# Interleaving the score operands by fours, with half the stacking transfers, and issuing the turned maxima from ScalarE

## The chip, the cores and the metric

The kernel runs on one core of a Trainium2 chip. The metric is the time of one execution on the device in microseconds (us). The engines are TensorE (PE; PEld is its weight load), VectorE (DVE), ScalarE (ACT) and GpSimd (POOL). SyncE (SP) computes nothing: it issues transfers and waits.

## The reference, cut to what matters

A small vision tower on x of shape (4, 64, 128, 64): patches through a real Fourier transform and a linear map (4 batches of 1,024 tokens with 64 channels), a state-space mixer with a batch norm, and a block with attention and eight experts. The change touches the attention alone:

```python
h = _rmsnorm(x, ln1_w)
q = (h @ wq.T).reshape(Bx, Tx, NH, HD).transpose(0, 2, 1, 3)   # NH, NKV = 4, 2; HD = 16; Tx = 1024
k = (h @ wk.T).reshape(Bx, Tx, NKV, HD).transpose(0, 2, 1, 3)
v = (h @ wv.T).reshape(Bx, Tx, NKV, HD).transpose(0, 2, 1, 3)
q = q * cos + _rotate_half(q) * sin
k = k * cos + _rotate_half(k) * sin
k = jnp.repeat(k, NREP, axis=1)
v = jnp.repeat(v, NREP, axis=1)
scores = jnp.einsum('bhtd,bhsd->bhts', q, k) / jnp.sqrt(jnp.float32(HD))
scores = jnp.where(causal[None, None], scores, jnp.float32(-1e+30))
att = jax.nn.softmax(scores, axis=-1)
y = jnp.einsum('bhts,bhsd->bhtd', att, v).transpose(0, 2, 1, 3).reshape(Bx, Tx, Cx)
x = x + y @ wo.T
```

The expert stage that follows needs the tokens of all of this.

## The kernel before, in words

**Operands of the scores.** Queries and keys are split into a high part (rounded to float32r) and a low remainder, and stacked over partitions so that one product with 64 rows gives high·high + high·low + low·high and subtracts the row's maximum as well. QT[128, batch, 2, 1024] holds the queries: 64 partitions for each of the two key heads g, and the two query heads of a key head one behind the other in the free dimension. KT[128, batch, 1024] holds the keys. Within its 64 partitions a head has 16 of high, 16 of high, two rows for the negative maximum in two parts (rows 32 and 33, against ones in KT) and 16 of low. `stack_queries` (L345) issues twelve transfers for a batch, `stack_keys` (L376) six, each of 16 partitions by 4 KB; SyncE issues all 72 in the order batch 0's queries, batch 0's keys, batch 1's queries and keys, and so on, each group behind the splits (`rot_split`) that it needs. Behind them come the three loads of the experts' weights.

**Two passes over the scores.** A first pass (`max_slot` on TensorE, L1254, products L1287 with the causal mask's products L1282; `find_max` on VectorE, L957, reduction L968) finds each row's maximum in units over three banks. For each of eight (batch, half) pairs, `HALVES`, TensorE turns the finished maxima (L1264), ScalarE copies them into `placing` (`place_max`, L730), and SyncE moves them into QT (`maxima_to_queries`, L400, four transfers of 2 partitions by 2 KB). The second pass (`prob_unit`, L1291, products L1306) waits for them; ScalarE takes the exponential (L757), GpSimd masks the diagonal (L512), and `pv_group` (L1310, products L1322) multiplies with V, which carries ones for the denominator. ScalarE copies the result out (L728), SyncE moves the denominators (`denominators`, L409, four transfers), ScalarE inverts them (L690, L694) and GpSimd multiplies.

**What sets the order.** Each engine's program is written out in order and waits on semaphores. TensorE's is the hand-written string `ORDER`: "s" is a slot of the first pass, a turn or a step of the next stage, "p" a product of the second pass, "v" a step with V. It begins with 25 slots, 12 units of half 0, 6 of half 1, the turn of half 0 and 6 more units; then the first two "p". SyncE's single queue takes everything in this order: stacking, weights, maxima and denominators by step, the tokens' high and low parts for the experts (L434, L435), the routing weights. `ring_after` gives the step after which ScalarE runs `place_max`.

**The beginning.** GpSimd fills KT and QT with zeros (L469, L470) and two pairs of rows of KT with ones (L472, L473), and only then copies the edge of x as a pad for the second and the fourth load (L478). SyncE waits for the fills before it stacks.

Of the kernel before, what the change touches and what calls it, by code (L numbers as in the profile page):

```python
# [26 lines left out]
P = 128  # L27
# [39 lines left out]
HEAD_ORDER = [0, 2, 1, 3]  # L67


def max_units():  # L70

    units = []
    for tb, s0 in [(tb, 0) for tb in range(SBLK)] + [(tb, 4) for tb in range(4, SBLK)]:
        n = min(tb + 1 - s0, 4)
        if n < 3:
            units += [(tb, s0, n, (0, 1)), (tb, s0, n, (2, 3))]
        else:
            units += [(tb, s0, n, (h,)) for h in HEAD_ORDER]  # L80
    return units
# [63 lines left out]
def vit_tower(nc, x, tok_W, params_d, dft_d, rope_d, masks_d, w1_d, w3_d, w2_d, out):  # L145
# [12 lines left out]
    with ExitStack() as ctx:  # L158
# [196 lines left out]
        def _(sp):  # L355
# [44 lines left out]
            def maxima_to_queries(k):  # L400

                b, half = HALVES[k]
                sp.wait_ge(max_staged, k + 1)
                for h in range(HEADS):
                    r = CHAN * (h // 2) + 32
                    sp.dma_start(cut(QT[r:r + 2, b, h % 2, :], half).bitcast(F32),  # L406
                                 placing[2 * h:2 * h + 2, k % 2, :].bitcast(F32)).then_inc(max_placed[k % 2], 16)

            def denominators(k):  # L409
# [7 lines left out]
                for h in range(HEADS):  # L417
                    sp.dma_start(cut(rden, k % 2)[32 * h:32 * h + HD],
                                 cut(attn_o[b], half)[32 * h + HD:32 * h + 2 * HD]).then_inc(den_in[k % 2], 16)

            moves = [(-1, maxima_to_queries, 0)]
            for n in range(NSTEP):
                moves += [(n, maxima_to_queries, slot[1]) for slot in ring_after.get(n, []) if slot[0] == "turn" and slot[1]]
# [32 lines left out]
        def _(pool):  # L456
# [23 lines left out]

            pool.wait_ge(patches_ready, BATCH)
            flatV = V.rearrange("p b j g d -> p (b j g) d")
            pool.memset(flatV[:, :, HD:32], 1.0).then_inc(v_blank, 1)
# [30 lines left out]
            def split_weights():  # L514

                pool.wait_ge(moe_w_in, 32)
                pool.wait_ge(keys_in[BATCH - 1], 16 * 3 * KV)
# [45 lines left out]
        def _(act):  # L563
# [104 lines left out]
            def place_values(b):  # L668
# [4 lines left out]
                act.activation(V[:, b, :, :, 0:HD].rearrange("p j g d -> p (j g) d"),  # L673
# [14 lines left out]
            def denominators_log(k):  # L688
                act.wait_ge(den_in[k % 2], 16 * HEADS * (k // 2 + 1))
# [867 lines left out]
```

## Time and profile before

| | |
|---|---|
| median of three runs | 532.42 us (531.77 to 532.62) |
| the profiled execution | 534.54 us |
| its span in the profile | 532.8 us, 1.7 us lie around it |
| mean granted TensorE clock | 0.861 of full speed |
| TensorE busy | 423.2 us (79%) |
| VectorE busy | 272.0 us (51%) |
| ScalarE busy | 216.7 us (41%) |
| GpSimd busy | 117.2 us (22%) |
| DMA | 33.06 MB, mean 62 GB/s |

The busy time says how much an engine works over all stages, not which one a stage waits for; TensorE's includes work that is modelled as pipelined, so 79% is no measure of what is left. The chain of waits follows the span back from its last instruction, at each step to what released it. Idle time of an engine that is not in that chain costs nothing. The stages lie at: patches and mixer 0 to 109 us, norms, queries, keys and values to 147, attention to 337, experts to the end.

### The profile page before, as it was taken

Reading aid. Unit: us, or ns where it says so; the run is one execution under the profiler, and the core shown is the slowest. Engines: PE = TensorE matmul, PEld = TensorE weight load, DVE = VectorE, ACT = ScalarE, POOL = GpSimd, SP = SyncE. Lnnn points to the kernel's source line nnn. Section 1 sums busy time; section 2 is a strip of 40 time slices with the busy share of each in tenths; the row PEclk is TensorE's granted clock in tenths of the full one; section 3 lists DMA queues with packets and bytes.
Section 4 is the critical chain, followed back from the end, with each engine's and each line's share of the span. In section 5 each row is a group of like instructions: output and inputs, shape, how many; then the busy total and the mean of one; then the engine's idle time right before and its main releaser. Section 6 shows DMA issues by size and latency. Waiting matters only on the chain.

```text
span 532.8 us, 7185 instructions
## 1 busy us (share of the span) xinstructions
PE 423.2 (79%) x2702; PEld 214.2 (40%) x2702; DVE 272.0 (51%) x458; ACT 216.7 (41%) x335; POOL 117.2 (22%) x103
## 2 busy tenths in 40 slices
PE   3999675567964099998999896279598999999995
PEld 3655221132752044543454442044343544444442
DVE  0014736628554059676876580026549555555552
ACT  0026416076100043486575866162543334433431
POOL 9400000003300011020412073102323212222222
PEclk9999959679755569599989987679989999999998
DMA  8840002000656600000000000459170342400000
GB/s 300 337 160 1 0 0 80 1 1 3 104 94 104 151 2 10 2 11 11 2 12 2 11 4 16 95 138 234 27 159 10 81 95 69 110 0 11 12 0 21
DMA packets 13934, 33.06 MB, mean 62 GB/s; under 512 B 7548, under 2 KB 7804, under 8 KB 13388
## 3 DMA queue, kind: packets, MB, share of 16 engines
q1 hardware_dynamic: 9532, 30.63, 23.2%
q10 hardware_dynamic: 4368, 1.97, 1.3%
q8 instruction: 22, 0.36, 0.3%
q14 instruction: 12, 0.10, 0.1%
HBM read 21.32 MB, written 1.18 MB: 42 GB/s over the span
## 4 chain that ended last, share of the span: by engine, by line
PE 56%; DVE 13%; SPq 11%; ACT 10%; DMA 5%; issue 4%; POOLq 0%; POOL 0%; DVEq 0%; ACTq 0%
PE ps L1380 12%; PE ps L1410 10%; PE ps L1124 7%; PE ps L1322 6%; SPq L350 6%; PE ps L1118 5%; PE ps L1287 4%; PE ps L1306 4%; DVE work L1087 4%; SPq L380 3%; DMA QT<-placing 2%; ACT early L757 2%; PE ps L1422 2%; SPq L406 2%; PE ps L1264 2%
## 5 line engine op out<-in xcount | busy, mean ns | idle before, releaser
L968 DVE TENSOR_REDUCE small<-ps 128x1 f32<-128x512 f32 (+3 forms) x160 | 92.7, 632 | 66.3 <-PE ps L1287 65.0
L1087 DVE TENSOR_TENSOR work<-early,ps 128x512 f32<-128x512 f32 x96 | 65.7, 686 | 73.8 <-ACT early L791 44.0
L1380 PE MATMUL ps<-QT,KT 64*128 64x512 f32 x384 | 82.0, 437 | 24.0 <-DMA QT<-low 10.5
L757 ACT ACTIVATE early<-ps 128x1024 f32<-128x1024 f32 (+3 forms) x96 | 73.8, 809 | 64.5 <-PE ps L1306 63.8
L791 ACT ACTIVATE early<-ps 128x512 f32<-128x512 f32 x96 | 56.5, 598 | 100.3 <-PE ps L1380 95.0
L1306 PE MATMUL ps<-QT,KT 64*128 64x512 f32 (+3 forms) x192 | 49.2, 461 | 27.7 <-DMA QT<-placing 23.6
L1287 PE MATMUL ps<-KT,QT 64*128 64x512 f32 (+3 forms) x192 | 67.7, 479 | 3.6 <-DVE small L968 2.2
L1124 PE MATMUL ps<-work,params 128*128 128x512 f32 (+2 forms) x104 | 51.2, 696 | 18.7 <-DVE work L862 12.3
L1380 PEld LDWEIGHTS ps<-QT,KT 64*128 64x128 f32 x384 | 39.8, 190 | 63.8 <-issue 29.4
L1410 PE MATMUL ps<-work,early 128*64 128x512 f32 x256 | 63.7, 619 | 0.8 <-DVE work L1087 0.8
L553 POOL TENSOR_TENSOR work<-work 128x512 f32<-128x512 f32 x24 | 30.8, 1282 | 121.9 <-DVE work L1075 121.9
L512 POOL TENSOR_SCALAR_AFFINE_SELECT early<-early 128x512 f32<-128x512 f32 x32 | 20.4, 642 | 140.0 <-ACT early L757 140.0
L1306 PEld LDWEIGHTS ps<-QT,KT 64*128 64x128 f32 x192 | 24.2, 212 | 55.5 <-issue 26.1
L1322 PE MATMUL ps<-early 128*32 128x512 f32 (+3 forms) x384 | 45.3, 553 | 0.0
L1287 PEld LDWEIGHTS ps<-KT,QT 64*128 64x128 f32 x192 | 36.0, 234 | 16.7 <-DVE small L968 8.9
L1380 PE MATMUL ps<-QT,kparts 64*128 64x512 f32 x192 | 40.6, 402 | 0.0
L1075 DVE TENSOR_TENSOR work<-ps,early 128x512 f32<-128x512 f32 x32 | 22.1, 691 | 31.2 <-PE ps L1410 30.3
L1124 PEld LDWEIGHTS ps<-work,params 128*128 128x128 f32 (+2 forms) x104 | 16.6, 196 | 48.1 <-issue 19.3
L1282 PE MATMUL ps<-masks 64*128 64x128 bf16 (+1 forms) x192 | 30.9, 272 | 5.6 <-DMA KT<-kparts 4.1
L1118 PE MATMUL ps<-early,spec 64*64 64x256 f32 x512 | 31.6, 405 | 0.8 <-DVE spec L816 0.8
L1410 PEld LDWEIGHTS ps<-work,early 128*64 128x64 f32 x256 | 15.8, 138 | 31.8 <-issue 21.1
L1118 PEld LDWEIGHTS ps<-early,spec 64*64 64x64 f32 x512 | 19.8, 144 | 13.6 <-issue 5.4
(132 smaller groups left out, 400.0 us busy)
## 6 DMA issues: line engine op xcount, KB each, us to landing
early<-routing_weights SPq DMA_DIRECT2D x32, 256.0 KB, 6.2
early<-in_x SPq DMA_DIRECT2D x2, 2304.0 KB, 17.9
early<-in_x SPq DMA_DIRECT2D x2, 2048.0 KB, 12.7
QT<-high SPq DMA_DIRECT2D x32, 64.0 KB, 2.3
QT<-high SPq DMA_DIRECT2D x8, 256.0 KB, 4.7
QT<-low SPq DMA_DIRECT2D x8, 256.0 KB, 5.1
KT<-kparts SPq DMA_DIRECT2D x24, 64.0 KB, 2.3
work<-in_rope SPq DMA_DIRECT2D x2, 512.0 KB, 5.2
```

The costliest lines, as they stand in the source:

```text
L350: queue.dma_start(QT[CHAN * g + at:CHAN * g + at + HD, b, a, :].bitcast(F32), part[src:src + HD, b // 2, :].bitcast(F32)).then_inc(queries ...
L757: act.activation(PT[:, G % 4, a::2, 0:w], ps[:, bank:bank + 2, 0:w], ACT.Exp, scale=float(HD) ** -0.5).then_inc(probs_ready, 1)
L791: act.activation(silu1[:, n % 4, :], ps[:, n % 2, :], ACT.Silu).then_inc(silu_ready, 1)
L968: dve.tensor_reduce(dst, src, AX.X, ALU.max).then_inc(maxed, 1)
L1087: dve.tensor_tensor(hid[:, n % 6, :], silu1[:, n % 4, :], ps[:, 2 + n % 2, :], ALU.mult).then_inc(hid_ready, 1)
L1118: mm = pe.matmul(ps[CHAN * q:CHAN * (q + 1), 2 * hf + half, 0:256], spec[rows, r, :], xb[rows, t:t + 3 * STRIDE + 1:STRIDE, :], start=r == ...
L1124: return pe.matmul(ps[rows, bank, :], lhsT, rhs, start=True, stop=True)
L1287: mm = pe.matmul(ps[:, bank, at:at + ns * P], QT[rows, b, h % 2, P * tb:P * (tb + 1)], KT[rows, b, P * s0:P * (s0 + ns)], start=not diag, ...
L1306: mm = pe.matmul(ps[:, bank + g, 0:t1 - t0], KT[rows_of(g), b, P * j:P * (j + 1)], QT[rows_of(g), b, a, t0:t1], start=True, stop=True)
L1322: mm = pe.matmul(ps[32 * h:32 * h + 32, 7, t0 - HALF * half:HALF], V[:, b, j, h // 2, :], PT[:, G % 4, h, 0:t1 - t0], start=(j == 0), stop ...
L1380: return pe.matmul(ps[:, bank, :], w[rows, q, i, :], cut(t[k // 2], k % 2)[rows], start=term == 0, stop=term == 2)
L1410: mm = pe.matmul(ps[rows, 4 + m % 2, :], w2[:, m % EPAIRS, i + odd, :], hid[:, (3 * m + i) % 6, :], start=i == odd, stop=i == odd + 1)
```

## The change

It places the score operands so that four kinds of rows alternate: partition 4i is the maximum's or one's row (zero but for i = 0, 8, 16, 24), 4i+1 and 4i+2 are high, 4i+3 low of channel i, in KT high, low, high. Key head 0 then has channels 0 to 15, partitions 0 to 63, and key head 1 the rest, as before, but one transfer with a partition step of 4 fills a kind for both key heads: 6 transfers per batch for the queries and 3 for the keys, each of 32 partitions. For this the weights of the query heads are reordered on the host (`HEAD_OF`), and with them the output weights; the index of a head now has its key head in the lowest bit. V is written into even columns with the ones in the odd ones, so that one transfer with a step of 2 moves the denominators of all four heads. The turned maxima's two parts go to partitions 0 and 32 (64 and 96) by two transfers per half, which ScalarE issues after waiting for its own copy. GpSimd makes its fills behind the pad copies, and fills four single rows with ones instead of two pairs.

```diff
         def stack_queries(queue, b):
             for a in range(HEADS // KV):
-                for g in range(KV):
-                    src = CHAN * (b % 2) + HD * (2 * g + a)
-                    for at, part in ((0, high), (HD, high), (3 * HD, low)):
-                        queue.dma_start(QT[CHAN * g + at:CHAN * g + at + HD, b, a, :].bitcast(F32),
-                                        part[src:src + HD, b // 2, :].bitcast(F32)).then_inc(queries_in[b], 16)
+                src = CHAN * (b % 2) + 32 * a
+                for kind, part in ((1, high), (2, high), (3, low)):
+                    queue.dma_start(QT[kind:P:4, b, a, :].bitcast(F32),
+                                    part[src:src + 32, b // 2, :].bitcast(F32)).then_inc(queries_in[b], 16)
...
-                for g in range(KV):
-                    src = CHAN * (b // 2) + 32 * (b % 2) + HD * g
-                    for at, part in ((0, khigh), (HD, klow), (3 * HD, khigh)):
-                        sp.dma_start(KT[CHAN * g + at:CHAN * g + at + HD, b, :].bitcast(F32),
-                                     part[src:src + HD, :].bitcast(F32)).then_inc(keys_in[b], 16)
-
-            sp.wait_ge(pads_blank, 7)
+                src = CHAN * (b // 2) + 32 * (b % 2)
+                for kind, part in ((1, khigh), (2, klow), (3, khigh)):
+                    sp.dma_start(KT[kind:P:4, b, :].bitcast(F32),
+                                 part[src:src + 32, :].bitcast(F32)).then_inc(keys_in[b], 16)
+
+            sp.wait_ge(pads_blank, 9)
...
-            def maxima_to_queries(k):
-
-                b, half = HALVES[k]
-                sp.wait_ge(max_staged, k + 1)
-                for h in range(HEADS):
-                    r = CHAN * (h // 2) + 32
-                    sp.dma_start(cut(QT[r:r + 2, b, h % 2, :], half).bitcast(F32),
-                                 placing[2 * h:2 * h + 2, k % 2, :].bitcast(F32)).then_inc(max_placed[k % 2], 16)
-
...
-                for h in range(HEADS):
-                    sp.dma_start(cut(rden, k % 2)[32 * h:32 * h + HD],
-                                 cut(attn_o[b], half)[32 * h + HD:32 * h + 2 * HD]).then_inc(den_in[k % 2], 16)
-
-            moves = [(-1, maxima_to_queries, 0)]
+                sp.dma_start(cut(rden, k % 2)[0:P:2], cut(attn_o[b], half)[1:P:2]).then_inc(den_in[k % 2], 16)
+
+            moves = []
...
-            pool.memset(kt_flat.bitcast(F32), 0.0).then_inc(pads_blank, 1)
-            pool.memset(qt_flat.bitcast(F32), 0.0).then_inc(pads_blank, 1)
-            pool.wait_ge(pads_blank, 5)
-            pool.memset(kt_flat[32:34].bitcast(F32), 1.0).then_inc(pads_blank, 1)
-            pool.memset(kt_flat[96:98].bitcast(F32), 1.0).then_inc(pads_blank, 1)
-            pool.wait_ge(pads_blank, 7)
-
             for n in (1, 3):
...
+            pool.memset(kt_flat.bitcast(F32), 0.0).then_inc(pads_blank, 1)
+            pool.memset(qt_flat.bitcast(F32), 0.0).then_inc(pads_blank, 1)
+            pool.wait_ge(pads_blank, 5)
+            for r in range(0, P, 32):
+                pool.memset(kt_flat[r:r + 1].bitcast(F32), 1.0).then_inc(pads_blank, 1)
+            pool.wait_ge(pads_blank, 9)
...
                 act.activation(placing[:, k % 2, :], ps[0:2 * HEADS, slot_bank("turn", k, 0), :], ACT.Copy).then_inc(max_staged, 1)
+                b, half = HALVES[k]
+                act.wait_ge(max_staged, k + 1)
+                for a in range(HEADS // KV):
+                    act.dma_start(cut(QT[0:P:32, b, a, :], half).bitcast(F32),
+                                  placing[4 * a:4 * a + 4, k % 2, :].bitcast(F32)).then_inc(max_placed[k % 2], 16)
...
-                act.activation(PT[:, G % 4, a::2, 0:w], ps[:, bank:bank + 2, 0:w], ACT.Exp,
+                act.activation(PT[:, G % 4, 2 * a:2 * a + 2, 0:w], ps[:, bank:bank + 2, 0:w], ACT.Exp,
...
-                    pe.wait_ge(max_placed[k % 2], 16 * HEADS * (k // 2 + 1))
+                    pe.wait_ge(max_placed[k % 2], 16 * HEADS // KV * (k // 2 + 1))
```

SyncE's instructions from the end of stacking on, before; L380 stacks keys, L396 to L398 load weights, L406 places maxima and L418 moves denominators:

```order
L350 DMA QT<-low 16x1024
L380 DMA KT<-kparts 16x1024 x6
L396 DMA work<-in_w 64x1536 [waits v_ready]
L397 DMA work<-in_w 64x1536
L398 DMA early<-in_w 128x1024
L406 DMA QT<-placing 2x512 [waits max_staged]
L406 DMA QT<-placing 2x512 x3
L406 DMA QT<-placing 2x512 [waits max_staged]
L406 DMA QT<-placing 2x512 x3
L418 DMA work<-work 16x512 [waits den_blank,o_out]
```

And in the changed kernel, where the lines are L349, L378, L394 to L396 and L406 for the denominators:

```order
L349 DMA QT<-low 32x1024
L378 DMA KT<-kparts 32x1024 x3
L394 DMA work<-in_w 64x1536 [waits v_ready]
L395 DMA work<-in_w 64x1536
L396 DMA early<-in_w 128x1024
L406 DMA work<-work 64x512 [waits den_blank,o_out] x2
L406 DMA work<-work 64x512 [waits attn_ready,o_out] x6
```

The placing transfers have left the queue; the stacking ones have twice the partitions and half the count.

ScalarE's instructions at the first two turned maxima, before (L735 is the staging copy, L757 the exponential):

```order
L735 ACTIVATE placing<-ps 8x512 [waits max_turned]
L757 ACTIVATE early<-ps 128x2x512 [waits logits_t] x2
L757 ACTIVATE early<-ps 128x2x384 [waits logits_t] x2
L757 ACTIVATE early<-ps 128x2x256 [waits logits_t] x2
L735 ACTIVATE placing<-ps 8x512 [waits max_turned]
L757 ACTIVATE early<-ps 128x2x128 [waits logits_t] x2
```

And changed (L721 the copy, L725 the transfers, L748 the exponential):

```order
L721 ACTIVATE placing<-ps 8x512 [waits max_turned]
L725 DMA QT<-placing 4x512 [waits max_staged]
L725 DMA QT<-placing 4x512
L748 ACTIVATE early<-ps 128x1024 [waits logits_t] x2
L748 ACTIVATE early<-ps 128x2x384 [waits logits_t] x2
L748 ACTIVATE early<-ps 128x2x256 [waits logits_t] x2
L721 ACTIVATE placing<-ps 8x512 [waits max_turned]
L725 DMA QT<-placing 4x512 [waits max_staged]
L725 DMA QT<-placing 4x512
L748 ACTIVATE early<-ps 128x2x128 [waits logits_t] x2
```

Behind each copy stand a wait for that copy and two transfers, ahead of the next exponential.

## Rows read from the trace of the kernel before

**Rows 1.** page, part 4: the chain that ended last, by engine
```profile
PE 56%; DVE 13%; SPq 11%; ACT 10%; DMA 5%; issue 4%; POOLq 0%; POOL 0%; DVEq 0%; ACTq 0%
```

**Rows 2.** list of waits, 187 to 340 us: engine, line, waited for: total us, times, longest
```profile
PE ps L1306 <- DMA QT<-placing: 23.6, 5, 20.6
...
ACT work L690 <- DMA work<-work: 2.6, 2, 2.3
```

**Rows 3.** timeline of SyncE's queue: start us, us, line, transfer, count
```profile
131.83 1.24 SPq L350 DMA_DIRECT2D QT<-high  x2
...
139.46 3.76 SPq L380 DMA_DIRECT2D KT<-kparts  x6
```

**Rows 4.** chain of waits, first turned maxima: start us, us, what
```profile
180.97 0.67 SPq L406
...
182.94 3.86 DMA QT<-placing
```

**Rows 5.** timeline of all engines, 136 to 187 us, with the idle time before
```profile
136.47 0.68 DVE L940 TENSOR_TENSOR kparts<-work,kparts 128x512 fp32r<-128x512 f32 x1
...
136.71 10.25 PE L1205 MATMUL ps<-params,work 64*128 64x32 f32 x61 [1.14 <-DVE work L934]
...
157.77 0.62 PE L1282 MATMUL ps<-masks 64*128 64x256 bf16 x4 [4.15 <-DMA KT<-kparts]
...
162.99 0.59 ACT L735 ACTIVATE placing<-ps 8x512 fp32r<-8x512 f32 x1 [14.42 <-PE ps L1264]
...
165.57 0.77 PE L1287 MATMUL ps<-KT,QT 64*128 64x512 f32 x1
...
186.94 1.22 PE L1306 MATMUL ps<-QT,KT 64*128 64x512 f32 x4 [20.59 <-DMA QT<-placing]
```

**Rows 6.** page, part 6: transfer, count, KB each, median us to landing
```profile
QT<-high SPq DMA_DIRECT2D x32, 64.0 KB, 2.3
...
QT<-high SPq DMA_DIRECT2D x8, 256.0 KB, 4.7
```

**Rows 7.** line L782, ScalarE's own issues: duration ns min/median/max
```profile
L782 ACTq DMA_DIRECT2D out<-work x8: 378/378/388, 399.4 to 530.4; - x8
```

**Rows 8.** chain of waits, turned maxima of half 2
```profile
215.91 0.60 ACT placing L735
...
218.39 1.66 DMA QT<-placing
```

**Rows 9.** stretches: us, busy by engine, PEclk, DMA share, GB/s
```profile
150.00:153.00 3.00, 3.00 (x19) 2.40 (x18) 2.99 (x7) 0.00 (x0) 0.00 (x0) 0.50 0.65 105
...
198.00:201.00 3.00, 3.00 (x28) 1.52 (x20) 3.00 (x6) 1.84 (x3) 0.00 (x0) 1.00 0.00 0
```

**Rows 10.** timeline of TensorE, first products of half 2
```profile
220.10 1.22 PE L1306 MATMUL ps<-QT,KT 64*128 64x512 f32 x4 [0.74 <-DMA QT<-placing]
```

**Rows 11.** chain of waits, denominators of half 6 and of the last
```profile
320.11 0.54 SPq L418
...
321.95 3.53 DMA work<-work
...
337.31 0.51 SPq L418
```

**Rows 12.** timeline of ScalarE, behind the staging copies of halves 4 and 7
```profile
268.88 1.94 ACT L757 ACTIVATE early<-ps 128x1024 f32<-128x1024 f32 x2 [4.21 <-PE ps L1306]
...
315.73 1.26 ACT L757 ACTIVATE early<-ps 128x256 f32<-128x256 f32 x2
```

**Rows 13.** timelines of GpSimd and VectorE: fills, and work beside GpSimd
```profile
12.31 3.50 POOL L472 MEMSET KT<- 2x4096 f32 x1
...
59.60 0.96 POOL L483 MEMSET early<- 128x1024 f32 x1 [23.17 <-PE ps L1118]
...
59.80 0.68 DVE L860 TENSOR_TENSOR work<-work 32x511 f32<-32x511 f32 x1
...
133.57 1.67 DVE L940 TENSOR_TENSOR kparts<-work,kparts 128x512 fp32r<-128x512 f32 x1 [0.23 <-ACT kparts L665]
```

More of the change, by code:

```diff
@@ L63, in param_columns @@
     return out, at
-HEAD_ORDER = [0, 2, 1, 3]
+HEAD_OF = [0, 2, 1, 3]
 def max_units():
@@ L77, in max_units @@
         if n < 3:
-            units += [(tb, s0, n, (0, 1)), (tb, s0, n, (2, 3))]
+            units += [(tb, s0, n, (0, 2)), (tb, s0, n, (1, 3))]
         else:
-            units += [(tb, s0, n, (h,)) for h in HEAD_ORDER]
+            units += [(tb, s0, n, (h,)) for h in range(HEADS)]
     return units
@@ L416, in denominators @@
                     sp.wait_ge(den_blank, 1)
-                for h in range(HEADS):
-                    sp.dma_start(cut(rden, k % 2)[32 * h:32 * h + HD],
-                                 cut(attn_o[b], half)[32 * h + HD:32 * h + 2 * HD]).then_inc(den_in[k % 2], 16)
-            moves = [(-1, maxima_to_queries, 0)]
+                sp.dma_start(cut(rden, k % 2)[0:P:2], cut(attn_o[b], half)[1:P:2]).then_inc(den_in[k % 2], 16)
+            moves = []
             for n in range(NSTEP):
-                moves += [(n, maxima_to_queries, slot[1]) for slot in ring_after.get(n, []) if slot[0] == "turn" and slot[1]]
                 moves += [(n - 3, denominators, k) for k in dens_at.get(n, [])]
@@ L688, in denominators_log @@
             def denominators_log(k):
-                act.wait_ge(den_in[k % 2], 16 * HEADS * (k // 2 + 1))
+                act.wait_ge(den_in[k % 2], 16 * (k // 2 + 1))
                 act.activation(cut(rden, k % 2), cut(rden, k % 2), ACT.Ln).then_inc(den_log, 1)
@@ L966, in find_max @@
                 src = ps[:, at % 3, 0:nh * ns * P].rearrange("p (h s) -> p h s", h=nh)
-                dst = maxima[:, tb // 4, h:h + nh, tb % 4] if s0 == 0 else maxima_far[:, h:h + nh, tb - 4]
+                to = maxima[:, tb // 4, :, tb % 4] if s0 == 0 else maxima_far[:, :, tb - 4]
+                dst = to[:, h::2] if nh > 1 else to[:, h:h + 1]
                 dve.tensor_reduce(dst, src, AX.X, ALU.max).then_inc(maxed, 1)
@@ L1272, in max_slot @@
                 if unit_order.index((b, i)) in first_unit:
-                    pe.wait_ge(keys_in[b], 16 * 3 * KV)
-                    pe.wait_ge(queries_in[b], 16 * 3 * HEADS)
+                    pe.wait_ge(keys_in[b], 16 * 3)
+                    pe.wait_ge(queries_in[b], 16 * 3 * HEADS // KV)
                 tb, s0, ns, heads = units[i]
                 nh = len(heads)
-                rows = rows_of(heads[0] // 2)
+                rows = rows_of(heads[0] % 2)
                 diag = s0 + ns == tb + 1
@@ L1286, in max_slot @@
                     at = n * ns * P
-                    mm = pe.matmul(ps[:, bank, at:at + ns * P], QT[rows, b, h % 2, P * tb:P * (tb + 1)],
+                    mm = pe.matmul(ps[:, bank, at:at + ns * P], QT[rows, b, h // 2, P * tb:P * (tb + 1)],
                                    KT[rows, b, P * s0:P * (s0 + ns)], start=not diag, stop=True, skip_group_check=diag)
@@ L1321, in pv_group @@
                 for h in range(HEADS):
-                    mm = pe.matmul(ps[32 * h:32 * h + 32, 7, t0 - HALF * half:HALF], V[:, b, j, h // 2, :],
+                    mm = pe.matmul(ps[32 * h:32 * h + 32, 7, t0 - HALF * half:HALF], V[:, b, j, h % 2, :],
                                    PT[:, G % 4, h, 0:t1 - t0], start=(j == 0), stop=(j == (SBLK - 1 if half else SBLK // 2 - 1)))
@@ L1505 @@
     put("out_w", _pair_diag(a["L0_attn_out_w"].T))
-    wq, wk = a["L0_ffn_wq"], a["L0_ffn_wk"]
+    wq = a["L0_ffn_wq"].reshape(HEADS, HD, CHAN)[HEAD_OF].reshape(HEADS * HD, CHAN)
+    wk = a["L0_ffn_wk"]
     put("wq", _pair_diag(wq.T))
@@ L1513 @@
     for h in range(HEADS):
-        wo[32 * h:32 * h + HD] = a["L0_ffn_wo"][:, HD * h:HD * (h + 1)].T
+        wo[32 * h:32 * (h + 1):2] = a["L0_ffn_wo"][:, HD * HEAD_OF[h]:HD * (HEAD_OF[h] + 1)].T
     put("wo", wo)
```

8 lines of the change are left out of this document (4 added, 4 removed).

## The prediction

> **What bounds the kernel now.** I read the chain of waits first, by engine: TensorE carries 56% of the span and SyncE's queue 11%, although SyncE computes nothing [rows 1]. The reader is to see that a queue that only issues transfers is on the path. The list of waits then says where: TensorE stood before the attention products (L1306) for 23.6 us in five waits, for the transfers QT<-placing, and one of the five is 20.6 us [rows 2]. SyncE's timeline tells why. From 131.83 on it issues 72 stacking transfers back to back, the first twelve in 139.46 - 131.83 = 7.63 us, so 0.64 us each [rows 3], then three weight loads, and only at 180.97 the four transfers of the first turned maxima, the last of them at 182.94, landed 3.86 us later [rows 4]. Those maxima had been staged by ScalarE at 162.99 + 0.59 = 163.58 [rows 5]: 17.4 us in a queue. Besides the 20.59 us there is a stop of 4.15 us before the score units of batch 1, for its keys [rows 5]. Together 24.7 us, with TensorE empty and no other engine at work on the path.
>
> **Term A, the stacking and the first maxima.** The transfers fall from 72 to 36, each of 32 partitions instead of 16. What an issue costs decides. The rows say 0.64 us from issue to issue for 64 KB [rows 3], and the 4 KB pieces of QT<-placing take as long, 0.67 us for the first [rows 4], so the price hangs on the instruction and not on the bytes. The Trainium skill ("DMA: Bandwidth & Descriptors", "Anatomy of one DMA", for another issuing path) gives a sequencer about 50 ns to dispatch a DMA, and its "Issuing engines are not separate DMA queues" calls issue time "usually small relative to the DMA itself"; by that, 36 issues fewer would save 1.8 us and the change would hardly be felt. The rows, over ten times as much, decide.
>
> The new calendar: six queries of batch 0 by 131.83 + 3.8 = 135.6; then the wait for the fourth split, done at 136.47 + 0.68 = 137.15 [rows 5]; twelve more transfers up to batch 1's keys, 144.8. A 64 KB transfer lands in 2.3 us, a 256 KB one in 4.7 us [rows 6]; 128 KB lies between, so batch 1 is there by 147.1 to 149.5. Batch 0's keys are there by 139.1 + 4.7 = 143.8 at the worst; TensorE is busy with the values (L1205) until 136.71 + 10.25 = 147.0 [rows 5], so nothing is gained before that. Batch 1's units would start right behind batch 0's, at 157.77 - 4.15 = 153.6, with no wait. Everything behind them moves by 4.15: the first maxima are staged at 159.4, TensorE ends its 25 slots at 165.57 + 0.77 - 4.15 = 162.2 [rows 5].
>
> ScalarE now issues the maxima, two transfers of four partitions. Its own issue of an output took 0.38 us [rows 7], SyncE's 0.60; the second starts 0.4 to 0.65 us after the copy. From there it is 1.66 us to land in an empty queue [rows 8] and 3.86 us behind the weight loads [rows 4]. Those loads are issued at 156.2 to 158.1 now, so they are in flight beside the maxima, though in another queue. The maxima land between 161.5 and 163.9, the attention products start between 162.2 and 163.9 instead of 186.94: 23.0 to 24.7 us. I take 24.0, between a free queue and one behind the loads. What is late next is TensorE's own slot work.
>
> Does the DMA side keep up? At one 64 KB transfer per 0.64 us its engines are 65% busy at 105 GB/s [rows 9]. If a byte costs the same afterwards, 128 KB takes 0.83 us and not 0.64; the twelve transfers end 2.3 us later, at 151.8 with the slower landing, still before 153.6. Cost zero, covered by the values and batch 0's units; were that cover gone, it would be those 2.3 us.
>
> **Term B, the later turned maxima.** For halves 2 to 5 TensorE waits 0.74 us [rows 10] and, with the other three, 23.6 - 20.6 = 3.0 us in all. From the copy's end, 216.51, to the last issue, 218.39, are 1.9 us [rows 8]; two issues on ScalarE leave 0.4 to 0.65. That is more than any of the four waits, so I take all 3.0; lower end zero, if a reduction is as late.
>
> **Term C, the denominators.** Four transfers become one, three issues of 0.64 less, 1.9 us each time. For six of the eight halves ScalarE takes them late anyway. For half 6 it waits 2.3 us (the longest wait for work<-work), in the chain from 320.11 to 325.48 [rows 2, 11]: 1.9 off, with 0 and 2.3 as ends, since 128 KB may land later. For the last half the four issues from 337.31 on stand directly before the token transfers that the expert stage waits for [rows 11]: 1.9 off, hardly uncertain.
>
> **Term D, what ScalarE pays.** Behind each staging copy it now waits for its own copy and issues twice: 0.8 to 1.3 us, I take 1.1, and the exponentials behind it start that much later. After halves 1 to 4 ScalarE is idle until the next products are there, 4.21 us for half 4 [rows 12] and a little less for the others, which hides it. Behind half 7's copy exponentials of 1.26 us follow without a pause [rows 12] and the chain runs over ScalarE shortly after, and half 5's exponentials are wanted at once by the products behind them. Two turns paid, +2.2 us; ends 0 and 3.9 (three turns at 1.3).
>
> **Term E, the blanks.** GpSimd fills KT and QT after the two pad copies instead of before them. At 3.50 us for 4,096 columns [rows 13] the two whole fills take 10.5 and the four rows of ones 14 us, from 36.4 to about 61. TensorE passed the pads without a wait before, and the next user of GpSimd's result comes at 131, so the move itself is free. Beside it VectorE now works on the first pair's mixer. A subtraction took 1.67 instead of 0.68 us beside a GpSimd addition, but one at 59.80, inside the fill at 59.60, took 0.68 [rows 13]: a fill costs it nothing. The Trainium skill ("SBUF — State Buffer", "Who interferes with whom") states this for two-input VectorE work against a GpSimd instruction that only writes; the trace agrees. I take 0. The even-column writes of V, the contiguous PT and the reordered heads change no counts and no columns: 0.
>
> **Sum:** -24.0 - 3.0 - 1.9 - 1.9 + 2.2 = -28.6 us. Against the profiled execution, 534.54 us (span 532.8), that is 505.9. The median of the runs is 532.42, 2.1 us lower, so the forecast is 503.8 us. A measurement here tells about 0.2% (1 us) from no change.
>
> **Rivals.**
> 1. *The first wait goes, the rest does not pay.* The 3.0 us turn into waits for VectorE's reductions, the first denominator lands late, three turns are paid at 1.3: -24.0 - 1.9 + 3.9 = -22.0, 510.4 us. For it: ScalarE is loaded late in the stage. Against: the waits of term B lie in the chain.
> 2. *TensorE's clock comes back earlier.* It is at its lower level (0.50 of 2.4 GHz) at 150 already and at the full one at 198 [rows 9], after 11 us of attention work. Without the pause that rise may come up to 10 us sooner, and half of that is won: 503.8 - 5 = 499 us. Against: from 150 to 153 TensorE was busy without a gap at the lower level [rows 9], so work alone did not raise it there.
> 3. *GpSimd's fills hold VectorE.* Ten instructions of the mixer at 1.67 - 0.68 = 0.99 us: +9.9, 513.7 us. The fill at 59.60 speaks against it.
> 4. *The interleaved destination runs on fewer DMA engines, and the kernel gets slower.* A row of 4 KB costs an engine 0.64 x 0.65 = 0.41 us. With 32 rows on 16 engines a transfer takes 0.83; on four engines 3.3 us. Then SyncE backs up, batch 1 is complete at 131.8 + 18 x 3.3 + 2.3 = 193.5, the attention starts 8.6 us later (166.34 - 157.77, [rows 5]) at 202.1, 15.2 later than before, and with -4.6 from the other terms the time is 543 us. It decides from 2.7 us per transfer on: 18 x 2.7 + 142.7 = 191.5, where the loss eats the 4.6. Against it: source and destination are whole rows as before, only farther apart.
>
> **Numbers.** Forecast 0.62, rival 1 0.18, rival 2 0.13, rival 3 0.04, rival 4 0.03. Range 498 to 510.5 us: it holds the forecast with its bounds and rivals 1 and 2. Faster than 531.4: 0.96; within 0.2%: 0.01; slower: 0.03.
>
> **What would show it.** SyncE's 36 stacking issues at about 0.64 us, ended near 156; no TensorE wait for KT<-kparts; the first L1306 product near 163; ScalarE's two issues within 1.3 us behind each copy; no wait over 0.3 us for QT<-placing later; one denominator issue, and token transfers right behind the last half's copy. Wrong would be issues of 1.2 us and more (the price is by the byte), a first product after 166, VectorE's mixer steps above 0.8 us between 42 and 61, or TensorE waits on ScalarE that grow by more than 4 us.

## The result and the profile after

| | before | changed |
|---|---|---|
| median of four runs | 532.10 us (531.23 to 532.62) | 502.55 us (501.07 to 506.38) |
| ratio | | 0.9457 [0.9403, 0.9511] |
| the profiled execution | 534.54 us | 502.43 us |
| its span | 532.8 us | 500.0 us |
| mean granted TensorE clock | 0.861 | 0.893 |

The kernel is 5.4% faster; the forecast was 503.8 us. The medians differ by 29.6 us, the two profiled spans by 32.8. Two more measurements of the changed kernel, below, gave 27.7 and 28.4 us; so the forecast's -28.6 is compared with 28 to 30, and single terms with the traces.

Two parts of the page of the changed kernel come first: its chain by engine, and two rows of the transfers with their size and their median time from issue to landing.

```profile
PE 59%; DVE 14%; ACT 10%; issue 8%; DMA 3%; POOL 3%; SPq 1%; ACTq 0%; POOLq 0%; DVEq 0%
...
QT<-high SPq DMA_DIRECT2D x16, 128.0 KB, 2.7
...
KT<-kparts SPq DMA_DIRECT2D x12, 128.0 KB, 2.7
```

SyncE's queue is down from 11% of the chain to 1% [rows 1]: it no longer sets the end. A transfer of 128 KB lands in 2.7 us, near the 2.3 of 64 KB and far from the 4.7 of 256 KB [rows 6].

The waits of TensorE in the attention (who waited, for what; us in total, times, longest):

```profile
PE ps L1298 <- DMA QT<-placing: 3.7, 1, 3.7
...
PE ps L1314 <- POOL early L498: 2.1, 1, 2.1
```

23.6 us in five waits for the maxima [rows 2] have become one of 3.7. The second line is new, and comes back under term D. SyncE's timeline, with start, duration and number of issues, shows the new calendar:

```profile
128.24 1.21 SPq L349 DMA_DIRECT2D QT<-high  x2
...
151.43 1.87 SPq L378 DMA_DIRECT2D KT<-kparts  x3
153.35 0.59 SPq L394 DMA_DIRECT2D work<-in_w  x1
...
154.62 0.59 SPq L396 DMA_DIRECT2D early<-in_w  x1
...
309.15 0.59 SPq L420 DMA_DIRECT2D QT<-high  x1
```

An issue still costs 0.6 us for twice the bytes (1.87 for three), the stacking ends at 153.30, and the three weight loads follow at once. The maxima, in the chain of waits (start, duration, what):

```profile
154.47 0.59 ACT placing L721
155.08 1.09 ACTq L725
156.20 5.21 DMA QT<-placing
```

They were staged at 155.06. The first of the two issues took 1.09 us, the second began at about 156.20, and from there it was 5.21 us to land, in a queue that held nothing else. The timeline of TensorE: a score unit of the 25 opening slots, and the first attention product with its wait; then a product with V behind half 7's maxima.

```profile
157.05 0.77 PE L1279 MATMUL ps<-KT,QT 64*128 64x512 f32 x1
...
161.55 1.22 PE L1298 MATMUL ps<-QT,KT 64*128 64x512 f32 x4 [3.73 <-DMA QT<-placing]
...
288.28 0.85 PE L1314 MATMUL ps<-early 128*32 128x384 f32 x8 [2.10 <-POOL early L498]
```

The product starts at 161.55 instead of 186.94 [rows 5]. Cut at four landmarks, the two spans compare so:

| stretch | before | changed | difference |
|---|---|---|---|
| start to the first query transfer | 131.83 | 128.24 | -3.6 |
| to the first attention product | 55.1 | 33.3 | -21.8 |
| to the first token transfer | 152.8 | 147.6 | -5.2 |
| to the end of the span | 193.0 | 190.85 | -2.2 |

The first and the last line are not the change's. The first query transfer started at 127.4 to 132.1 us in the thirteen traces on record, with the fills early (131.83, 131.98, 127.41) as with the fills late (127.94, 132.09), and the stage behind the token transfers took 190.2 to 194.2 in kernels that have the same code there. What goes with the early or late start is TensorE's granted clock in the mixer: from 60 to 80 us it averaged 0.83 in the five traces that start at 127.4 to 128.2, and 0.58 to 0.69 in the eight that start at 130.1 to 132.1. The kernel before was profiled with the late start, the changed one with the early.

The second line holds a little of this too. In versions with 36 stacking transfers, the first maxima are staged 26.8 to 26.9 us behind the first query transfer in the three traces that start early, and 27.9 to 28.0 in the five that start late. So some 1.1 of the 21.8 us is not the change's. Below, "first product" is the stretch from the first query transfer to the first attention product, and "attention" the stretch from there to the first token transfer.

### The profile page after: what moved, and what is told of

The parts are those of the page before. It is cut to its first block, busy times and chain, and to the rows that moved or that the text cites. A ratio compares the mean times of both kernels' runs of the same rounds, so it can differ in the third digit from the quotient of the medians.

```text
span 500.0 us, 7112 instructions
## 1 busy us (share of the span) xinstructions
PE 417.1 (83%) x2702; PEld 211.4 (42%) x2702; DVE 272.0 (54%) x458; ACT 217.0 (43%) x335; POOL 124.4 (25%) x105
## 3 DMA queue, kind: packets, MB, share of 16 engines
HBM read 21.32 MB, written 1.18 MB: 45 GB/s over the span
## 4 chain that ended last, share of the span: by engine, by line
PE 59%; DVE 14%; ACT 10%; issue 8%; DMA 3%; POOL 3%; SPq 1%; ACTq 0%; POOLq 0%; DVEq 0%
PE ps L1372 12%; PE ps L1402 11%; PE ps L1116 7%; PE ps L1279 6%; PE ps L1314 6%; PE ps L1110 5%; DVE work L1079 4%; PE ps L1298 4%; DVE small L960 2%; PE ps L1274 2%; PE ps L1197 2%; PE ps L1256 2%; PE ps L1414 2%; ACT early L748 2%; PE ps L1091 1%
## 5 line engine op out<-in xcount | busy, mean ns | idle before, releaser
L782 ACT ACTIVATE early<-ps 128x512 f32<-128x512 f32 x96 | 56.5, 598 | 98.9 <-PE ps L1372 93.6
L748 ACT ACTIVATE early<-ps 128x1024 f32<-128x1024 f32 (+3 forms) x96 | 73.9, 811 | 45.7 <-PE ps L1298 41.7
L1402 PE MATMUL ps<-work,early 128*64 128x512 f32 x256 | 62.7, 610 | 0.8 <-DVE work L1079 0.8
L1116 PE MATMUL ps<-work,params 128*128 128x512 f32 (+2 forms) x104 | 48.2, 665 | 17.0 <-DVE work L853 10.2
L539 POOL TENSOR_TENSOR work<-work 128x512 f32<-128x512 f32 x24 | 30.7, 1281 | 120.5 <-DVE work L1067 120.5
L1067 DVE TENSOR_TENSOR work<-ps,early 128x512 f32<-128x512 f32 x32 | 22.1, 691 | 30.5 <-PE ps L1402 29.3
L1116 PEld LDWEIGHTS ps<-work,params 128*128 128x128 f32 (+2 forms) x104 | 15.8, 189 | 45.1 <-issue 17.3
L474 POOL TENSOR_TENSOR work<-work 128x512 f32<-128x512 f32 x6 | 8.8, 1459 | 66.8 <-DVE work L925 66.8
```

What stands on the lines that cost most here:

```text
L748: act.activation(PT[:, G % 4, 2 * a:2 * a + 2, 0:w], ps[:, bank:bank + 2, 0:w], ACT.Exp, scale=float(HD) ** -0.5).then_inc(probs_ready, 1)
L782: act.activation(silu1[:, n % 4, :], ps[:, n % 2, :], ACT.Silu).then_inc(silu_ready, 1)
L1116: return pe.matmul(ps[rows, bank, :], lhsT, rhs, start=True, stop=True)
L1402: mm = pe.matmul(ps[rows, 4 + m % 2, :], w2[:, m % EPAIRS, i + odd, :], hid[:, (3 * m + i) % 6, :], start=i == odd, stop=i == odd + 1)
```

## The experiments

All of them compute the whole output. They ran in three groups, each beside the kernel before, whose medians were 533.46, 533.20 and, in the third, 532.41 and 531.60 us. Two runs are the changed kernel once more, without an edit, as a yardstick.

> The changed kernel without an edit, on the chip of the runs beside it, as their yardstick. Its earlier runs gave 501.1 to 506.4 us. Expected 501 to 506 us, with the first product 33 to 35 us behind the first query transfer. The place of that first transfer (128 or 132 us) varies with the clock of the mixer stage and not with an edit behind it: it should be at one of these two again.

> The changed kernel without an edit once more, as the yardstick of this chip: 501 to 506 us, first product 33 to 34 us behind the first query transfer with TensorE waiting 3 to 4.5 us for the first maxima.

They measured 505.55 us (501.78 to 510.53), 0.9496 [0.9442, 0.9549], and 503.99 us (500.67 to 505.14), 0.9462 [0.9423, 0.9501]. So medians of one and the same kernel lie 3 us apart, and a difference of 2 us is read from traces only. The trace of the first is that of its longest run, 510.53 us; its first product is at 33.9 us, behind a wait of 3.70 us. The trace of the second has its first product at 32.8 us, behind a wait of 3.18 us, and its attention took 147.9 us.

### Each half of the change undone, and both

First the stacking in 72 transfers again, the layout kept (the queries shown, the keys alike):

```diff
-                for kind, part in ((1, high), (2, high), (3, low)):
-                    queue.dma_start(QT[kind:P:4, b, a, :].bitcast(F32),
-                                    part[src:src + 32, b // 2, :].bitcast(F32)).then_inc(queries_in[b], 16)
+                for g in range(KV):
+                    for kind, part in ((1, high), (2, high), (3, low)):
+                        queue.dma_start(QT[CHAN * g + kind:CHAN * (g + 1):4, b, a, :].bitcast(F32),
+                                        part[src + HD * g:src + HD * (g + 1), b // 2, :].bitcast(F32)).then_inc(queries_in[b], 16)
```

> The changed kernel with the stacking back at 72 transfers of 16 partitions (new layout, maxima still issued by ScalarE). Theory A, the maxima's place in SyncE's queue was the loss: the 4 us wait for batch 1's keys is back, but the weight loads are issued some 24 us later and are no longer in front of the maxima, so these land 2 to 3 us after the second issue instead of 5.2; the first attention product starts near 162 to 164 us (161.55 in the changed kernel) and the time is 502 to 505 us. Rival B, the number of stacking transfers was the loss: the first product stays near 180 to 187 us and the time is 523 us or more.

Measured: 505.08 us (503.94 to 509.54), 0.9502 [0.9459, 0.9545]. TensorE's waits and its first attention product:

```profile
PE ps L1276 <- DMA KT<-kparts: 3.9, 1, 3.9
...
167.55 1.22 PE L1300 MATMUL ps<-QT,KT 64*128 64x512 f32 x4 [1.17 <-DMA QT<-placing]
```

The stop for batch 1's keys is back at 3.9 us, 4.15 before [rows 5], but the wait for the maxima shrank by 2.6, and the first product came 2.2 us later (35.5 against 33.3), or 1.5 later than in the changed kernel's trace with the late start (33.9). Halving the transfers is worth 1 to 2 us once the maxima are out of the queue.

Then the maxima issued by SyncE again, two transfers, behind stacking and weights, the stacking left at 36:

```diff
+            def maxima_to_queries(k):
+                b, half = HALVES[k]
+                sp.wait_ge(max_staged, k + 1)
+                for a in range(HEADS // KV):
+                    sp.dma_start(cut(QT[0:P:32, b, a, :], half).bitcast(F32),
+                                 placing[4 * a:4 * a + 4, k % 2, :].bitcast(F32)).then_inc(max_placed[k % 2], 16)
...
-            moves = []
+            moves = [(-1, maxima_to_queries, 0)]
```

> The changed kernel with the turned maxima issued by SyncE again, behind stacking and weights (two transfers a half, 36 stacking transfers). In the changed kernel SyncE's queue is free at 155.2 and the first maxima are staged at 155.1. Theory: the first product starts at 161.5 to 162.5 as before, the later turns wait less than 0.3 us each because two issues are left of four, ScalarE's 1.1 us behind each copy is saved, and the time is 500 to 503 us, not slower than the changed kernel. Rival: ScalarE's own issue was the gain, and without it the first product starts after 175 us; or the later waits of 3 us come back, 505 us.

Measured: 505.54 us (500.73 to 507.23), 0.9471 [0.9426, 0.9517]. The maxima were staged at 159.53; SyncE had issued its last weight load at 158.44 and was free at 159.02. So nobody queued, and the first product stood at 33.4 us, as in the changed kernel. The order of the queues matters only as long as the queue is long.

Both edits together:

> The changed kernel with both undone: 72 stacking transfers and the maxima on SyncE; layout, two transfers a half and single denominator transfers stay. Theory: the two parts overlap, either alone takes away nearly all of the long wait and only both undone bring it back: first product near 183 to 187 us, and the time is that of the kernel before less 2 to 6 us, 526 to 530 us. Rival, the parts add: then this run's loss against the changed kernel is the sum of those of the two runs with one part undone.

Measured: 523.24 us (521.1 to 525.93), 0.9825 [0.9784, 0.9866]. Its first attention product:

```profile
182.18 1.22 PE L1304 MATMUL ps<-QT,KT 64*128 64x512 f32 x4 [20.38 <-DMA QT<-placing]
```

54.2 us after the first query transfer, against 55.1 before. By the ratios to the kernel before, the halves undone one by one cost at most 2.5 us each, together 17 to 20: either of them is enough to keep the first maxima out of the long queue. What is left of the gain, 10.2 us by the medians, lies mostly in the attention, which took 146.1 us against 152.8. The new layout keeps the single denominator transfer and two issues per half instead of four, which fits; how the 6.7 us divide was not tried. The trace has 3.9 us more ahead of the first query transfer (127.94), where no edit reaches.

### The order alone, on the kernel before

If order is enough, it should be so without the new layout. The kernel before, with only the first half's four transfers moved ahead of the stacking of batches 2 and 3 and of the weights:

```diff
+            maxima_to_queries(0)
...
-            moves = [(-1, maxima_to_queries, 0)]
+            moves = []
```

> The kernel before with one edit in SyncE's order: the first turned maxima are waited for and issued behind batch 1's keys, ahead of the stacking of batches 2 and 3 and of the weights. Layout, all 72 transfers, four transfers a half and the fills stay as before. Theory: the order in the one queue was the loss, not the count. The wait for batch 1's keys (4 us) stays, the maxima are staged 31 us behind the first query transfer, four issues and 1.7 us of landing bring the first product to 34.5 to 36 us behind it (55.1 before, 33.3 in the changed kernel), and the time is 19 to 21 us under the kernel before, 511 to 515 us. Rival: the 36 transfers behind reach batch 2 too late or another wait takes its place, and less than 12 us are won.

Measured: 531.03 us (528.51 to 533.95), 0.9979 [0.995, 1.0008]. That was a miss: nothing is won. The first product does come at 35.0 us with a wait of 0.99, but the next group of them reads

```profile
196.10 0.79 PE L1307 MATMUL ps<-QT,KT 64*128 64x512 f32 x2 [18.20 <-DMA QT<-placing]
```

The second half's maxima, staged at 174.11, are now the ones behind the remaining stacking, and were issued at 190.05. The wait had moved to the next customer of the same queue. With the first half's maxima ahead of batch 2's stacking and the second half's ahead of batch 3's:

```diff
             for b in (2, 3):
+                maxima_to_queries(b - 2)
                 stack_queries(sp, b)
                 stack_keys(b)
```

> The kernel before with the first two pairs of turned maxima moved ahead in SyncE's order: the first ahead of batch 2's stacking, the second ahead of batch 3's, the weights behind. Putting only the first ahead won nothing, since the second, staged 11.6 us later, then stood behind 36 stacking transfers and three loads and TensorE waited 18.2 us for it. Theory: the loss is that each maximum stands behind stacking that nobody needs yet; with both ahead (18 transfers, 11.4 us, fit between the two copies) the first product is 35 us behind the first query transfer, no wait for placed maxima is over 4 us, and the time is 510 to 515 us with all 72 transfers and nothing on ScalarE. Rival: the third maxima or batch 2's operands are late in turn (the queue holds 49 us of issues in any order), and the time stays above 522 us.

Measured: 515.73 us (514.11 to 519.41), 0.9701 [0.9654, 0.9749]. SyncE's timeline has both in front of their blocks. The first, staged at 158.55, is issued at once; the second, staged at 170.20, waits 3.0 us for the end of batch 2's stacking:

```profile
158.62 2.47 SPq L396 DMA_DIRECT2D QT<-placing  x4
...
173.20 2.45 SPq L396 DMA_DIRECT2D QT<-placing  x4
```

Order alone takes 16 of the 30 us: 3.0% with no new layout. Its first product is at 34.9 us, only 1.6 behind the changed kernel. The rest lies in the attention, 157.8 us against 147.6: TensorE waits 4.3 us in five waits for later maxima (none after the first in the changed kernel), and its granted clock was lower. The columns of the next rows are the stretch in us, its length, the busy us (count) of PE, PEld, DVE, ACT and POOL, the clock, the DMA share and GB/s. This kernel:

```profile
192.00:222.00 30.00, 28.03 (x167) 13.88 (x166) 22.14 (x39) 16.76 (x23) 5.01 (x6) 0.74 0.10 28
```

The changed kernel:

```profile
192.00:222.00 30.00, 28.34 (x199) 13.96 (x198) 22.79 (x41) 21.95 (x29) 5.03 (x6) 0.84 0.03 10
```

As busy, but 167 matmuls against 199. The clock rose 17.8 us after the first product here, at 180.2, and 9.3 us after it in the changed kernel. Over the whole attention it averaged 0.84 against 0.88, which is some 15 us more at the lower level; if TensorE set the pace all the time, that would be 7.5 us (an estimate from these figures, and an upper one). With the waits it can cover the 10 us. What kept the clock low was not tried.

### What holds the first maxima for 5 us

The changed kernel with the weight loads held until the first maxima have landed:

```diff
+            sp.wait_ge(max_placed[0], 16 * HEADS // KV)
             sp.dma_start(w_raw[0:CHAN], w1_d).then_inc(moe_w_in, 16)
```

> The changed kernel with SyncE's three weight loads held until the first turned maxima have landed. Theory: the maxima took 5.2 us from the last issue because the weight loads, issued 0.5 to 1.7 us before, filled the DMA engines, although they are in another queue; without them they land in 1.7 to 2.5 us, TensorE's wait of 3.7 us goes to 0 to 0.7 and the first product comes 30 us behind the first query transfer instead of 33.3. Time 3 us under the unedited kernel beside it. Rival: the landing of 5.2 us is the price of the first issue on ScalarE or of batch 2's and 3's operands; then the wait stays over 3 us and the time is the same.

Measured: 502.22 us (498.27 to 505.79), 0.9437 [0.9376, 0.9497]. Its chain, and TensorE's first attention product:

```profile
158.92 1.09 ACTq L726
160.04 1.80 DMA QT<-placing
...
161.97 1.22 PE L1299 MATMUL ps<-QT,KT 64*128 64x512 f32 x4 [0.32 <-DMA QT<-placing]
```

1.80 us to land instead of 5.21, a wait of 0.32 instead of 3.73, the first product at 31.0 instead of 33.3 us. What held the maxima was the weight loads in flight, though they were issued by another engine. The median is 3.3 us below that of the changed kernel beside it (505.55), but the two intervals overlap, so the effect rests on the trace.

The other way to the same end: SyncE issues all maxima, the first pair ahead of the weights, and ScalarE none.

```diff
+            maxima_to_queries(0)
             sp.dma_start(w_raw[0:CHAN], w1_d).then_inc(moe_w_in, 16)
```

> The changed kernel with all turned maxima issued by SyncE, the first pair ahead of the three weight loads. Theory: ahead of the loads in the same queue they land in 1.7 to 2.5 us from the last issue, TensorE's first wait is under 0.7 us, and ScalarE is free of the 1.1 us behind each copy: first product 30 us behind the first query transfer, time 3 to 5 us under the unedited kernel. Rival: the loads issued 0.6 us later share the DMA engines all the same and the landing stays over 3.5 us; then the time is within 1.5 us of the unedited kernel.

Measured: 500.36 us (497.83 to 502.69), 0.941 [0.936, 0.946]; the yardstick beside it 505.55, and the two intervals overlap by a little. Its chain and TensorE's timeline:

```profile
158.61 1.82 DMA QT<-placing
...
160.57 0.74 PE L1303 MATMUL ps<-QT,KT 64*128 64x512 f32 x4 [0.28 <-DMA QT<-placing]
```

First product at 30.5 us, attention 145.4 against 147.6, which gives 5.0 us in the traces, as the medians say (5.2). It has the lowest median here. Once the stacking is short, the issues can be left to the engine that computes nothing, if they stand ahead of the loads; what this spares ScalarE is 1.1 us that can be shown (term D).

### Denominators by four, and the fills first

```diff
-                sp.dma_start(cut(rden, k % 2)[0:P:2], cut(attn_o[b], half)[1:P:2]).then_inc(den_in[k % 2], 16)
+                for h in range(HEADS):
+                    sp.dma_start(cut(rden, k % 2)[32 * h:32 * (h + 1):2],
+                                 cut(attn_o[b], half)[32 * h + 1:32 * (h + 1):2]).then_inc(den_in[k % 2], 16)
```

> The changed kernel with the denominators moved by four transfers of 16 partitions instead of one of 64. Theory (term C): three issues of 0.64 us more each time; of the eight times the last one counts in full, the token transfers start 2.5 instead of 0.5 us behind the last output copy's end, and half 6 makes ScalarE wait again some 2 us; together 2 to 4 us over the unedited kernel. Rival: only the last one counts, 1.9 us; or neither, because the expert stage's start waits for something else.

Measured: 505.02 us (503.63 to 507.44), 0.951 [0.9456, 0.9563], 0.5 us under its yardstick, so the medians tell nothing. ScalarE's timeline, and SyncE's first token transfer:

```profile
297.80 0.63 ACT L678 ACTIVATE work<-work 128x512 f32<-128x512 f32 x1 [2.24 <-DMA work<-work]
...
308.19 0.60 ACT L716 ACTIVATE work<-ps 128x512 f32<-128x512 f32 x1 [0.27 <-PE ps L1316]
...
311.26 0.59 SPq L422 DMA_DIRECT2D QT<-high  x1
```

From the end of the last half's copy (308.79) to the token transfer are 2.47 us; in the changed kernel, whose copy ends at 308.62, they are 0.53. That half is worth 1.94. Half 6's wait of 2.24 us is back too, but from the copy of half 7's maxima to the last half's copy it is 22.87 us against 22.38: it costs 0.5, the rest is covered by TensorE's work.

The fills of KT and QT ahead of the pad copies again, as in the kernel before, the four single rows kept:

> The changed kernel with GpSimd's fills of KT and QT ahead of the pad copies, as before. Theory: the place of the fills is free either way, the time stays within 1.5 us of the changed kernel's (501 to 504 us) and VectorE's mixer steps keep their 0.68 and 0.76 us. Rival: the 3.6 us by which the changed kernel's profile is ahead at 128 us come from the fills' place; then the queries' first transfer goes from 128.2 back to 131 to 132 us and the time to 505 to 507 us.

Measured: 507.05 us (503.23 to 508.28), 0.95 [0.9457, 0.9542]. Its first product is at 35.0 us and its attention at 147.9; the first query transfer, 131.98, lies where it lay before with fills that were early and in this group with fills that were late (132.09). By its numbers the run came out as its rival had it (a start at 131 to 132, 505 to 507 us). But the late start stands as well in versions with late fills (131.62, 132.09), and goes with the clock of the mixer, so the traces show no cost of the fills' place. The first product is 1.7 us later than in the changed kernel: 1.1 of it is the later staging of all traces with the late start, 0.6 the landing, 5.81 us here.

## Why the prediction was right, and which steps were not

**Right in sum.** -28.6 was forecast; the medians say -29.6, -27.7 and -28.4. That is partly luck: A gave less than it was given, and C too. In the traces the two stretches that the change reaches give 27.0 us (27.3 in the third measurement's trace), and some 2.6 us of that go with the granted clock and with no term. One part is the 1.1 us of the staging above. The other is the stretch from the copy of half 6's maxima to that of half 7's, 13.21 us before and 11.71 changed: it took 13.2 to 13.3 us in the four traces in which the granted clock averaged 0.87 there (the kernel before, the kernel before reordered, maxima on SyncE, weights behind), and 11.7 in the nine in which it was 1.00. So the terms come to 24 to 25 us in the traces, and what makes up the 28 to 30 of the medians is not placed in full.

**Term A, -24.0 with bounds of 23.0 to 24.7, measured -21.8 (20.7 without the 1.1 us of the early start): the step that failed.** The calendar held: the price hangs on the issue, 36 issues from 128.24 to 153.30, no wait for KT<-kparts, the maxima staged 26.8 us after the first query transfer where 27.6 were forecast. The mis-sized piece is the landing. I gave ScalarE's issue 0.4 to 0.65 us and the transfer 1.66 to 3.86, the upper end taken from a row where the maxima stood behind the weight loads in one queue [rows 4]. In the runs:

| | issued by | weight loads | landing, us | TensorE waits, us |
|---|---|---|---|---|
| changed | ScalarE | just ahead, SyncE | 5.21 | 3.73 |
| changed, third time | ScalarE | just ahead, SyncE | 4.65 | 3.18 |
| changed again | ScalarE | just ahead, SyncE | 4.64 | 3.70 |
| denominators by four | ScalarE | just ahead, SyncE | 4.74 | 3.27 |
| fills first | ScalarE | just ahead, SyncE | 5.81 | 4.34 |
| maxima on SyncE | SyncE | just ahead | 4.71 | 2.75 |
| 72 transfers | ScalarE | behind | 2.38 | 1.17 |
| weights behind | ScalarE | behind | 1.80 | 0.32 |
| first on SyncE | SyncE | behind | 1.82 | 0.28 |

Just ahead of the maxima the loads make it 4.6 to 5.8 us from either queue, behind them 1.8 to 2.4. Another queue did not separate the two: in the window from 156 to 159 below, the DMA engines are 98% busy. The Trainium skill ("DMA: Bandwidth & Descriptors", "Issuing engines are not separate DMA queues") says that transfers of different engines run on the same 16 DMA engines and interleave; by that, the maxima had nothing to gain from ScalarE's queue once their turn had come, and these rows agree.

The issue was mis-sized too, 1.09 us for the first of the two and not 0.4; with one row of a different transfer [rows 7] as its only source, the term deserved a wider bound.

**Term B, -3.0: held.** No later wait for QT<-placing is left. With the halves counted from 0, it is 87.8 us from the copy of half 1's maxima to that of half 5's, against 91.4 before: 3.6 us, in four stretches that gained 0.6, 0.8, 1.3 and 0.9. In the last three, 3.0 us together, the mean granted clock was the same in both kernels (0.75, 1.00 and 0.92); in the first it was 0.81 before and 0.90 changed.

**Term C, -1.9 twice: right for the last half (1.94), too much for half 6 (0.5).** I read the wait of 2.3 us and its place in the chain as its price. The wait is there, but other work on the path ends only 0.5 us ahead of it. A wait in the chain is worth what is late next, which I had said of others and not worked out here.

**Term D, +2.2 for two turns: one is shown with 1.1, the other is not.** Against the version in which ScalarE issues nothing and SyncE the maxima first, it is 1.1 us more from the copy of half 5's maxima to half 6's (17.33 against 16.25). The granted clock was 1.00 there in both. At this clock it took 17.3 us in all six traces of the new layout in which ScalarE issues, and 16.25 in the two in which it does not. ScalarE's timeline in the changed kernel shows the mechanism:

```profile
257.21 1.04 ACTq L725 DMA_DIRECT2D QT<-placing  x2
258.36 0.87 ACT L748 ACTIVATE early<-ps 128x512 f32<-128x512 f32 x2 [1.18 <-PE ps L1298]
...
286.26 1.04 ACTq L725 DMA_DIRECT2D QT<-placing  x2
287.40 1.30 ACT L748 ACTIVATE early<-ps 128x256 f32<-128x256 f32 x2 [1.18 <-issue]
```

And in the version without the issues:

```profile
255.41 0.59 ACT L731 ACTIVATE placing<-ps 8x512 fp32r<-8x512 f32 x1 [0.93 <-PE ps L1261]
255.90 0.57 ACT L753 ACTIVATE early<-ps 128x512 f32<-128x512 f32 x1
```

With the issues the next exponential starts 1.18 us behind the copy, without them directly.

Behind half 7's copy the exponentials stand 1.18 us behind two issues as well, and the stretch to the last copy is 0.9 us longer than without (22.38 against 21.45). But the clock was 0.77 there against 0.84, so the price of this turn is not shown. The wait of 2.10 us for a mask (the row at 288.28 above) is new against the kernel before, but it is not these exponentials': the chain has GpSimd there, busy without a gap with five other operations from 281.20 on.

```profile
281.20 1.24 POOL work L492
...
286.23 1.27 POOL H L483
287.49 0.65 POOL early L498
```

The mask starts when they end, and the version without ScalarE's issues waits 1.5 us at the same place. From half 2's copy to half 3's it is 1.0 us longer than without the issues (21.65 against 20.69) at a clock of 0.75 against 0.79, and from half 1's to half 2's 0.95 shorter at 0.90 against 0.81; both can be the clock alone.

**Term E, 0: held.** VectorE's mixer steps beside the late fills took 4.57 us for six, 4.56 before.

**The rivals.** 1 (the rest does not pay, 510.4) fell with the list of waits. 2 (the clock comes back earlier, 499) fell. The windows of the changed kernel:

```profile
150.00:153.00 3.00, 2.93 (x18) 1.90 (x16) 2.70 (x7) 0.00 (x0) 0.00 (x0) 0.50 0.88 191
...
156.00:159.00 3.00, 1.82 (x10) 1.09 (x7) 2.93 (x7) 0.00 (x0) 0.00 (x0) 0.50 0.98 216
...
167.00:170.00 3.00, 3.00 (x17) 1.68 (x20) 0.72 (x2) 0.78 (x2) 0.64 (x1) 0.50 0.00 0
...
170.00:173.00 3.00, 3.00 (x22) 0.84 (x21) 1.82 (x3) 0.66 (x2) 0.64 (x1) 0.86 0.02 5
```

A mean of 0.86 between the levels 0.50 and 1.00 puts the rise at 170 + 3 x 0.14 / 0.50 = 170.8, 9.3 us after the first product. Before, the window from 195 to 198 put it at 197.0, 10.1 us after it:

```profile
195.00:198.00 3.00, 3.00 (x19) 0.54 (x18) 1.04 (x2) 0.32 (x2) 0.64 (x1) 0.66 0.04 11
```

In the version with the weights behind, which waited only 0.32 us ahead of the first product, it came later than 10 us:

```profile
169.00:172.00 3.00, 3.00 (x14) 0.91 (x13) 0.69 (x1) 1.25 (x3) 0.33 (x1) 0.50 0.04 11
```

So the rise came earlier in the changed kernel almost only because the attention did, and a shorter pause did not bring it sooner. 3 (fills hold VectorE) fell with term E. 4 (fewer DMA engines) fell with the first of these rows: 191 GB/s at a share of 0.88 from 150 to 153, where 64 KB transfers moved 105 at 0.65 [rows 9], so more bytes for each unit of busy time and not fewer. (Its threshold has a slip: 18 x 2.7 + 142.7 is 191.3, not 191.5; nothing rests on it.)

## What to carry to other kernels

A queue that issues transfers has its own time, here about 0.6 us each whatever the bytes from 4 to 128 KB; what is urgent must be ahead of what is long, and before anything is moved, the next customer of that queue must be looked at too, since the wait may only change its place. Two ways to shorten a queue that each suffice do not add up: undo them one by one before you pay for both. Moving an urgent small transfer to another engine's queue spares it the issues ahead of it, not the bytes in flight, so hold the big loads, if they have time, until it has landed.

## What was not expected of the hardware

Two transfers of 8 KB each, the second issued at about 156.20 by another engine than the three weight loads of 153.35 to 155.21, took 5.21 us to land; with the loads behind them, 1.80. The first of ScalarE's two issues took 1.09 us, and later pairs 1.04 together (257.21, 286.26). The granted clock rose 9.3 us after the first product with a pause of 3.73 us ahead of it and 10.1 with 20.59, but 12.2 with 20.38 (both undone), 13.7 with 0.32 (weights behind) and 17.8 with 1.02 (the interleaved order): no order by the pause, and the traces do not show what sets it. And the share of DMA engines rose only from 0.65 to 0.88 while the rate rose from 105 to 191 GB/s, as the transfers grew from 64 to 128 KB.
